# Moving one weight-maximum reduction on VectorE and the Newton steps on GpSimd within the chunk loop

**Profile.** One profiled execution on the slowest core, in us unless ns is written; L12 is line 12 of the kernel. 1 busy time (PEld: TensorE's weight loads), 2 busy tenths in 40 slices (PEclk: granted clock), 3 DMA queues, 4 the chain that ended last, 5 costly groups with the idle time before them and its releaser, 6 DMA issues.

```text
span 526.3 us, 17870 instructions
## 1 busy us (share of the span) xinstructions
PE 468.9 (89%) x6291; PEld 381.6 (72%) x6291; DVE 411.7 (78%) x849; ACT 283.3 (54%) x537; POOL 260.3 (49%) x468
## 2 busy tenths in 40 slices
PE   1789998989989899798985599999999999999996
PEld 0667876778767777677764388888888888888884
DVE  3678999899999999999878547777777777677775
ACT  3437878688787887788884033333333333333321
POOL 4434677467775677765753433343433425334222
PEclk9779999899999999999997579999999999999999
DMA  8513564655657456465442331222122212220000
GB/s 262 188 64 109 185 203 147 188 164 187 191 153 210 154 193 197 153 192 174 137 158 83 126 107 59 66 67 82 48 79 66 64 58 82 66 64 27 22 16 1
DMA packets 34451, 62.98 MB, mean 120 GB/s; under 512 B 5693, under 2 KB 10174, under 8 KB 34240
## 3 DMA queue, kind: packets, MB, share of 16 engines
q1 hardware_dynamic: 29376, 49.24, 29.6%
q0 software_dynamic: 4992, 12.60, 7.9%
HBM read 51.06 MB, written 13.50 MB: 123 GB/s over the span
## 4 chain that ended last, share of the span: by engine, by line
PE 65%; DVE 15%; issue 10%; ACT 6%; POOL 3%; DMA 1%; DVEq 0%; POOLq 0%; ACTq 0%
PE ps L621 20%; PE ps L634 19%; PE ps L435 6%; PE ps L393 5%; PE ps L492 3%; DVE AR L729 3%; PE ps L445 2%; ACT AR L1092 2%; DVE XR L760 2%; ACT ps L1096 2%; DVE AR L673 2%; DVE AR L723 2%; PE ps L590 2%; PE ps L418 2%; PE ps L376 1%
## 5 line engine op out<-in xcount | busy, mean ns | idle before, releaser
L621 PEld LDWEIGHTS ps<-AR,W 128*128 x1872 | 132.1, 99 | 39.8 <-issue 1.1
L621 PE MATMUL ps<-AR,W 128*128 128x128 f16 x1872 | 156.3, 221 | 0.9 <-ACT AR L1183 0.9
L634 PE MATMUL ps<-W,ST 128*128 x624 | 150.4, 326 | 0.0
L1192 ACT ACTIVATE ST<-ST 128x512 f16<-128x512 f32 x78 | 49.3, 632 | 116.3 <-DVE ST L1018 116.3
L1340 POOL DMA_INDIRECT out<-AR x39 | 39.7, 1018 | 117.1 <-DVE AR L1050 115.3
L1018 DVE SCALAR_TENSOR_TENSOR ST<-ps,TAs,B1S 128x512 f32<-128x512 f32 x78 | 58.6, 751 | 48.7 <-PE ps L621 48.7
L1279 POOL TENSOR_TENSOR W<-ST,W 128x512 f16<-128x512 f32 x64 | 75.3, 1176 | 43.1 <-ACT W L1136 42.6
L729 DVE TENSOR_TENSOR AR<-ps,CT 128x512 f32<-128x512 f32 x128 | 82.2, 684 | 7.8 <-PE ps L435 7.7
L1030 DVE SCALAR_TENSOR_TENSOR ST<-ST 128x512 f16<-128x512 f32 x78 | 53.6, 687 | 15.7 <-ACT ST L1192 15.7
L1335 POOL DMA_INDIRECT AR<-scr,AR x39 | 40.7, 1044 | 32.8 <-issue 22.3
L393 PE MATMUL ps<-xT,WA 128*128 128x128 f16 x768 | 51.9, 228 | 3.3 <-DVE WA L699 2.2
(11 more groups left out here) (143 smaller groups left out, 738.1 us busy)
## 6 DMA issues: line engine op xcount, KB each, us to landing
ST<-in_w SPq DMA_DIRECT2D x128, 256.0 KB, 3.9
scr<-XR SPq DMA_DIRECT2D x32, 256.0 KB, 2.1
XR<-in_x SPq DMA_DIRECT2D x32, 128.0 KB, 4.3
AR<-in_b SPq DMA_DIRECT2D x1, 1024.0 KB, 5.3
AR<-in_wall SPq DMA_DIRECT2D x2, 388.0 KB, 3.7
AR<-scr,AR POOLq DMA_INDIRECT x39, 3.4
out<-AR POOLq DMA_INDIRECT x39, 2.5
ST<-in_cst SPq DMA_DIRECT2D x1, 576.0 KB, 3.7
```

Source lines behind the costliest of these rows:

```text
L621: a = e.matmul(dst, W[:, off:off + 57472][:, bass.ds(place_of(s), 128)], XT16[s % 2][:, xl * 256 + k * 128:xl * 256 + (k + 1) * 128], star ...
L634: a = e.matmul(PS[4 + s % 2][:, 0:w], src[h % 4][:, fs], W[:, off:off + 57344 + w][:, bass.ds(place_of(s), w)], start=(f == 0 and w == 512 ...
L1192: e.activation(HH[h % 4], H32[h % 2], ACT.Relu).then_inc(a_hh, 1)
```

**Starting point.**

| what | value |
|---|---|
| median of three runs | 527.57 us |
| the profiled execution's own time | 528.09 us |
| its span | 526.3 us |
| PE busy | 468.9 us (89%) |
| DVE (VectorE) busy | 411.7 us (78%) |
| ACT (ScalarE) busy | 283.3 us (54%) |
| POOL (GpSimd) busy | 260.3 us (49%) |
| DVE busy from 180 to 220 us | 37.20 of 40 us |
| POOL busy from 180 to 220 us | 29.06 of 40 us |
| DVE busy from 300 to 526 us | 156.11 of 226 us |

**Task.**

```python
xn = _layernorm(x, axis=-1)                      # x: (4, 1024, 256) float32
x = x + attn(xn) + ffn(xn)

# attn: causal linear attention, 16 heads of 16, chunks of 128, phi(x) = elu(x) + 1
def step(carry, blk):
    S, z = carry
    q_c, k_c, v_c = blk
    scores = jnp.where(mask, jnp.einsum('bhcd,bhkd->bhck', q_c, k_c), 0.0)
    num = jnp.einsum('bhck,bhke->bhce', scores, v_c) + jnp.einsum('bhcd,bhde->bhce', q_c, S)
    den = scores.sum(-1) + jnp.einsum('bhcd,bhd->bhc', q_c, z)
    return ((S + k_c^T v_c, z + k_c.sum(axis=2)), (num, den))
# y = num / (den + 1e-06); attn = y @ w_proj.T

# ffn: each token goes to the expert of its largest gate logit, 8 experts, 256 -> 1024 -> 256
for e in range(8):
    mask = (top_idx == e)[..., None]
    h = relu(xn @ w1[e] + b1[e]); out = out + mask * (h @ w2[e] + b2[e])
```

**Change tried.**

`w_max(2 * p)` moves from its place between the first two maskings and `y` to the end of the iteration, just ahead of `w_max(2 * p + 1)`, and a wait inside `w_max` goes. On GpSimd, `nn_end` moves from ahead of `km` to behind it, and `nn_begin` from behind `xl` to the end of the iteration, behind the second `w_lo`. No work is added or left out.

```diff
--- before.py
+++ after.py
@@ -764,8 +764,6 @@
                     return
                 ex = n // 8
                 e.wait_ge(d_wm[n % 4], 16 * (n // 4 + 1))
-                if n % 8 == 0 and n > 0:
-                    e.wait_ge(v_mx, ex)
                 e.tensor_reduce(MX8[:, n % 8 // 4, n % 4:n % 4 + 1], staged(n, 0), X_AX, ALU.max,
                                 apply_absolute_value=True).then_inc(v_wmx, 1)
                 if n % 8 == 7:
@@ -938,7 +936,6 @@
                     s_mask(p - 3, 0)
                     s_mask(p - 3, 1)
                 largest(p)
-                w_max(2 * p)
                 if eights(p, 13) in (0, 1, 2):
                     own(eights(p, 13))
                 if on(p - 4):
@@ -967,6 +964,7 @@
                 if on(p + 2):
                     sums(p + 2)
                     na(p + 2)
+                w_max(2 * p)
                 w_max(2 * p + 1)
                 if p == NC + 1:
                     ahead(3)
@@ -1280,9 +1278,8 @@
 
             nn_begin(1)
             for p in range(NC + 5):
-                if on(p) and p % 2 == 0:
-                    nn_end(p + 1)
                 if p == 0:
+                    nn_end(1)
                     e.wait_ge(d_cst, 16)
                     e.tensor_copy(id16[:, :], cc(C_ID, 128)).then_inc(p_id, 1)
                 if p == 1:
@@ -1296,6 +1293,8 @@
                     e.tensor_copy(tri16[:, :], TRI).then_inc(p_tri, 1)
                 if on(p - 2):
                     km(p - 2)
+                if on(p) and p % 2 == 0 and p > 0:
+                    nn_end(p + 1)
                 if eights(p, 12) in (0, 1, 2):
                     counts(eights(p, 12))
                 q = list(new_quarters(p))
@@ -1303,14 +1302,14 @@
                     w_lo(n)
                 if on(p):
                     xl(p)
-                if on(p + 2) and p % 2:
-                    nn_begin(p + 2)
                 for n in q[1:]:
                     w_lo(n)
                 if eights(p, 13) in (0, 1, 2):
                     carry(eights(p, 13))
                 if eights(p, 14) in (0, 1, 2):
                     own_slot(eights(p, 14))
+                if on(p + 2) and p % 2:
+                    nn_begin(p + 2)
 
 
             e.wait_ge(S["pv"], NC)
```

**Forecast.** The prediction took VectorE's order and its hand-overs to TensorE and back to set the chunk loop's iteration length. From 527.6 us, +9.5 (later maskings), -1.4 (`largest` iterations) and +4 (late Newton steps) gave 540 us, range 531 to 548.

**Outcome.** Change in run time: +1.2%.

The changed kernel takes 534.24 us (median of four runs, 532.43 to 535.48), against 527.74 us for the kernel before beside it. The ratio is 1.0122, with a 95% interval of 1.0091 to 1.0154: slower by about 6.4 us. The kernel before was measured again beside each group of experiments (525.69 and 526.36 us there), so kernels are compared by their ratio to it; the ratios are as recorded and can differ from the quotient of the two medians by up to 0.4%. The profiled execution's span grows from 526.3 to 532.3 us.

The account below looks back on a forecast made before the run.

Parts of the forecast that it names:

- Slower, where forecast slower: Sign of the whole change: slower by over 0.2% had chance 0.84, within 0.2% 0.04, faster by over 0.2% 0.12.
- The reduction costs nothing where it stands: VectorE, between maskings and reciprocal: the 0.68 us weight reduction fills a wait for TensorE's transpose and inter matmuls.
- The maskings start 0.45 us later, 21 times, and 7 iterations gain 0.2 us: VectorE: paired reductions delay maskings and reciprocal by 0.45 us, +9.5 us; small operations of `largest` partly fill the hole, -1.4 us.
- 9.5 - 1.4 = 8.1: VectorE's terms: 21 iterations at 0.45 us later, +9.5 us; 7 iterations with `largest` gaining perhaps 0.2 us, -1.4 us.
- The Newton steps end 0.8 us later, 0.3 us after VectorE is ready, and `nb`'s overlap stays; 0.3 us in 14 even iterations, +4 us: GpSimd: Newton steps behind `w_lo` and `km` delay `nb`; the next `w_lo` replaces `km` beside it: +4 us.
- `nb` off `km`'s path, 518 us: Strongest opposite case: `nb` takes 0.4 us, the hole is filled, 14 even iterations gain about 0.7 us; faster had chance 0.12.

**Why the prediction was right, and where its terms were off.**

**The main cause.** The change costs time twice, in about equal parts, each through order alone: VectorE's maskings start later and leave a hole behind them, and `nb` starts late and beside `w_lo`. The moved reduction alone made the kernel 1.17% slower (0.72 to 1.61%) and lengthened the odd iterations from 7.55 to 7.82 us (a length is the distance between the starts of two successive `res`). Both GpSimd moves alone made it 0.82% slower (0.42 to 1.22%) and lengthened four iterations, 6, 14, 22 and 30, by 1.19 us each; the last Newton steps moved behind `km` alone had 0.73% (0.49 to 0.97%) and 1.09 us. Added up over iterations 5 to 30 of the profiles, the two parts are 3.7 and 4.6 us, and the full change 8.2. By the times they add to 1.99%, against the full change's 1.22% (0.91 to 1.54%); that difference stays open.

**Slower, where forecast slower: right.** 540 us was forecast, with a range of 531 to 548; 534.24 us was measured. The forecast rise of 12 us was about twice the measured 6.4 us: the way of the change and the idle time ahead of the reciprocal were foreseen, the sizes less so.

**"The reduction costs nothing where it stands": right.** Shortened in its old place from 512 columns to 8, it fell from 0.68 to 0.15 us, 0.64 us of waiting for TensorE's `inter` matmuls took its place, and the kernel stayed where it was (ratio 1.0017, 0.9986 to 1.0048). VectorE is 93% busy from 180 to 220 us, but a good part of that only fills gaps that TensorE's turn of transpose and `inter` would leave.

**"The maskings start 0.45 us later, 21 times, and 7 iterations gain 0.2 us": right in mechanism, too large.** The reciprocal does wait 0.70 us now, and comes 1.98 us after the start of the maskings, as before. But the delay is 0.27 us an iteration, not 0.45: the maskings start 2.04 us after the start of `res` in place of 1.77. The sum added the second reduction's 0.68 us to the end of the first; in the trace two reductions that follow each other last 1.25 us together, and the masking's record starts 0.08 us before the last one's end. Also only the 13 odd iterations bear it in full, 13 x 0.27 = 3.5 us. The even ones with the moved reduction alone stay within 0.11 us of their old length, save 6, 14, 22 and 30 with +0.13 to +0.27. In iteration 8 `nb` ends 0.15 us behind the `w_lo` beside it in both kernels, and that `w_lo` ends 7.98 us after the last `res` before and 7.97 with the reduction moved, so the later maskings are swallowed there. The iterations with `largest`, every fourth, gain 0.02 us (8, 16, 24) or 0.07 (12, 20, 28) and not 0.2. In all +3.7 us against the forecast's 9.5 - 1.4 = 8.1: this is the mis-sized term.

**"The Newton steps end 0.8 us later, 0.3 us after VectorE is ready, and `nb`'s overlap stays; 0.3 us in 14 even iterations, +4 us": that `nb` is late was right, the total is near by luck, the way to it wrong.** `nb` waits 0.70 to 0.85 us and not 0.3 in seven iterations of the full change, 0.38 us in two, and not at all in the rest. The cost of the two GpSimd moves is 4.6 us. It falls on four iterations, at 1.19 us each, and hardly on the other ten. The step that failed is to price the overlap as unchanged. Before, `nb` took 1.08 us beside `km` but ended 0.1 us after the exponential for which `phi` waits as well, so it was nearly free. Once `nb` starts late, nothing hides it: with `w_lo` held back until `nb` was done, `nb` took 0.41 us in place of 1.23 and iteration 6 fell from 8.74 to 7.94 us, 0.80 of the 1.19 us. In iterations 10, 18 and 26, which the forecast had rising, the late order even saves 0.15 us: `nb` bears the meeting with `w_lo` there, and a small routing operation (128x64) that took 1.19 us beside it before takes 0.21 us.

**The overlap itself.** In all kernels here `nb`, a one-input operation from SBUF to SBUF, takes 0.40 to 0.42 us when it meets neither `km` nor `w_lo`. Where one of these has started before it, it ends about 0.15 us behind that one: 1.23 us against a `w_lo` of 1.16 us that started 0.08 us earlier. Where `nb` comes first it isn't slowed: in iteration 12 of the kernel before it starts 0.16 us ahead of `w_lo` and takes 0.41 us. The Trainium skill, "SBUF — State Buffer", section "Who interferes with whom", says that VectorE and GpSimd share a pair of SBUF ports by an exclusive lock, that a `tensor_scalar` can be in the mode which takes it, and that the loser blocks for the whole instruction, while a `tensor_reduce` on trn2 never contends. The trace agrees with both: the 1.23 and 0.41 us above, and the two weight reductions, which take 1.25 us with a `w_lo` across most of them in iteration 6 of the full change (reductions from 50.66, `w_lo` from 50.82 us) and the same 1.25 us without one, with the reduction moved alone. That `nb` ran in the mode in question no row shows.

**Why the measured 6.4 us are fewer than the 8.2 counted.** Part of the profile before is slow for another reason, TensorE's clock. Its iteration 11 took 8.73 us and not 7.55, at a mean granted clock of 0.80 where iterations 19 and 27 have 1.00: 1.2 us. The loop's last five iterations took 42.05 us before and 40.68 after, 1.4 us less, nearly all of it in the very last: 8.75 us at a clock of 0.50 before, 7.33 us at 0.73 after. 8.2 - 1.2 - 1.4 = 5.6 us, and the span grows by 6.0. Whether the change had a hand in the clock isn't shown; it was 0.50 in that last iteration in two of the other six profiles, too, and 0.72 to 0.99 in four, and the last five iterations took from 38.3 to 42.9 us.

**"`nb` off `km`'s path, 518 us": did not happen.** Where `nb` no longer meets `km` it meets `w_lo`, which stands behind the Newton steps in `km`'s place: 1.23 us in place of 1.08. And the hole isn't filled: the reciprocal waits 0.70 us in it.

**What to carry to other kernels.**

An engine that is 93% busy may still hold operations that cost nothing, since they stand in the wait for another engine; before one is moved, ask what the engine would do in that hole and what waits at the new place. An operation slowed by its neighbour on another engine can be free as long as something else ends later, and turns into a cost when its start slips: count the slack from the next consumer's other input, not from the operation's length. Where a loop has several kinds of iterations, measure each kind's length, as a cost in four of thirty-two is lost in an average.

**What the runs showed beyond that.**

The iteration after one of the long ones (10, 18 or 26) sometimes takes about 1.2 to 1.5 us more: eight times in five of the eight profiles. In the profile before it is iteration 11; the table of stretches (us, busy time of the engines, then the granted clock, DMA share and GB/s) shows it:

```profile
86.00:90.60 4.60, 2.81 (x44) 2.00 (x42) 4.57 (x9) 4.17 (x9) 4.19 (x8) 1.00 0.28 91
90.60:95.00 4.40, 4.20 (x32) 3.46 (x33) 3.02 (x7) 1.70 (x5) 1.35 (x2) 0.61 0.69 181
95.00:99.00 4.00, 4.00 (x69) 3.46 (x71) 3.19 (x9) 2.93 (x6) 1.43 (x2) 1.00 0.47 164
```

The mean granted clock falls to 0.61, so most of this stretch ran at the lower of TensorE's two levels (1.2 and 2.4 GHz). TensorE had been idle for 1.99 us just before, until `res`, and its first sixteen matmuls of scores then took 1.57 us in place of 1.15. These are the scores of iterations 11, 19 and 27 of that same profile:

```profile
90.80 1.57 PE L435 MATMUL ps<-AR 32*128 32x256 f32 x16 [1.99 <-DVE XR L760]
...
156.83 1.15 PE L435 MATMUL ps<-AR 32*128 32x256 f32 x16 [1.99 <-DVE XR L760]
...
221.68 1.15 PE L435 MATMUL ps<-AR 32*128 32x256 f32 x16 [1.99 <-DVE XR L760]
```

The idle time ahead of them is the same, and iterations 19 and 27 keep a granted clock of 1.00 and their 7.55 us. So neither the long iteration nor the length of that gap is enough to bring the dip on. In all eight dips the clock over the iteration is 0.80 or 0.81. What decides when it comes wasn't tried. It is also why the table of iteration lengths takes the odd iterations at their usual length.

`nn_begin` at the end of the iteration, alone, shortened iterations 8, 16 and 24 from 8.66 to 7.96 us, the largest gain of any kind of iteration here, as `nb` took 0.58 us there in place of 1.19, and lost it again in the other even ones.
